# Token rows gathered inside the attention kernel, and one of two operand copies moved to ScalarE

## The diff under test

The stage `embed` and the tensor `h0` are gone. GpSimd gathers each batch's four tiles of rows straight into the stream's buffer `h`, and VectorE adds the position table there, ahead of the statistics. The clearing of `disp` becomes eight transfers of 1 MB, one for each batch, from one zeroed row of 1 KB per partition. The tile `XT` is laid into the first half of the exponentials' buffer `EX`, and ScalarE waits for `sc_ready` before it writes there again. Of the two copies of `psO` into `bT` for each tile of tokens, VectorE keeps the first (even f), and ScalarE does the second (`turned_b`), behind its cast for the next tile.

```diff
--- before.py
+++ after.py
@@ -114,51 +114,6 @@
 def rows(dram, b):
 
     return dram[bass.ds(b, 1)].rearrange("a (t p) c -> p (a t) c", p=P)
-
-
-def embed(nc, d):
-
-    with Scope(nc) as s:
-        ids = s.sb("ids", [P, B * NT], I32)
-        pe = s.sb("pe", [P, NT, C])
-        h = s.sb("h_emb", [P, B, NT, C])
-        ids_in, pe_in = s.sem("ids_in"), s.sem("pe_in")
-        got = [s.kept_sem(f"rows_in{b}") for b in range(B)]
-        blank = s.sb("blank", [P, 16 * C])
-        added, stored = s.sem("pe_added"), s.sem("h0_stored")
-        cleared, blanked = s.sem("blank_ready"), s.sem("table_blanked")
-        with nc.Block() as block:
-
-            @block.gpsimd
-            def _(pool):
-                pool.wait_ge(ids_in, 16)
-                for b in range(B):
-                    for j in range(NT):
-                        pool.indirect_dma_start(
-                            h[:, b, j, :], None, d["emb"][:, :],
-                            bass.IndirectOffsetOnAxis(ids[:, b * NT + j:b * NT + j + 1], 0)).then_inc(got[b], 16)
-
-            @block.vector
-            def _(dve):
-                nc.vector.memset(blank[:, :], 0.0).then_inc(cleared, 1)
-                dve.wait_ge(pe_in, 16)
-                for b in range(B):
-                    dve.wait_ge(got[b], 16 * NT)
-                    nc.vector.tensor_tensor(h[:, b], h[:, b], pe[:, :, :], ALU.add).then_inc(added, 1)
-
-            @block.sync
-            def _(sp):
-                sp.dma_start(ids[:, :], d["ids"]).then_inc(ids_in, 16)
-                sp.dma_start(pe[:, :, :], d["pe"].rearrange("(t p) c -> p t c", p=P)).then_inc(pe_in, 16)
-
-                sp.wait_ge(cleared, 1)
-                for i in range(4):
-                    sp.dma_start(d["disp"].rearrange("(i p r) c -> i p (r c)", i=4, p=P)[i], blank[:, :]).then_inc(blanked, 16)
-                for b in range(B):
-                    sp.wait_ge(added, b + 1)
-                    sp.dma_start(d["h0"][b].rearrange("(t p) c -> p t c", p=P), h[:, b]).then_inc(stored, 16)
-                sp.wait_ge(stored, 16 * B)
-                sp.wait_ge(blanked, 64)
 
 
 def merge_turns(batch, when, turns):
@@ -218,7 +173,6 @@
         SB = two("sb", [P, NH, 6, HD], BF16)
         AT = two("aT", [KS, NH, T], BF16)
         BT = two("bT", [KS + 3, NH, T], BF16)
-        XT = two("xT1", [P, 2, T])
         GA = SA
         OV = [a[:, :, :, :].rearrange("p h s d -> p (h s d)")[:, 0:8 * P].bitcast(F32) for a in SA]
         GT = two("gT", [KS + 3, NH, P], BF16)
@@ -237,7 +191,12 @@
         CATT = [e[:, :, :].rearrange("p q (c n) -> p (q c) n", n=T) for e in EX]
         GATE = [x[:, :, :].rearrange("p (c j) n -> p c (j n)", c=2) for x in LE]
         MIXT = [x[:, :, :].rearrange("p (c j) n -> p c (j n)", c=2) for x in GL]
+        XT = [e[:, 0, :].rearrange("p (c n) -> p c n", n=T) for e in EX]
         SC = [e[0:2 * GR, 1, 512:512 + T] for e in EX]
+        ids = s.sb("ids", [P, B * NT], I32)
+        pe_ = s.sb("pe", [P, NT, C])
+        zeros = s.sb("zeros1", [P, C])
+        ids_in, pe_in, zero_ready, blanked = s.sem("ids_in"), s.sem("pe_in"), s.sem("zero_ready"), s.sem("table_blanked")
         PSA = [s.ps(f"psA1_{k}", [P, 2, 512]) for k in range(STREAMS)]
         PSO = [s.ps(f"psO1_{k}", [P, 512]) for k in range(STREAMS)]
         PSX = [s.ps(f"psX1_{k}", [P, 512]) for k in range(STREAMS)]
@@ -275,7 +234,7 @@
                  self.ov_turned, self.o_used, self.lo_ready, self.ls_in, self.local_ready, self.cat_psum, self.cata_ready,
                  self.catd_ready, self.z_psum, self.gate_ready, self.bct_psum, self.m_ready, self.y_psum, self.h_ready,
                  self.mv2_ready, self.sd2_ready, self.x1_ready, self.x1t_psum, self.x1t_ready, self.sc_psum, self.sc_ready,
-                 self.h_out, self.x1_out, self.sc_out, self.dve_order) = [s.sem(f"{n}_1_{k}") for n in names]
+                 self.h_out, self.x1_out, self.sc_out, self.dve_order) = [(s.kept_sem if n == "h_in" else s.sem)(f"{n}_1_{k}") for n in names]
 
         class Past:
 
@@ -289,7 +248,7 @@
                  self.catd_ready, self.z_psum, self.gate_ready, self.bct_psum, self.m_ready, self.y_psum, self.h_ready,
                  self.mv2_ready, self.sd2_ready, self.x1_ready, self.x1t_psum, self.x1t_ready, self.sc_psum, self.sc_ready,
                  self.h_out, self.x1_out, self.sc_out) = [n * x for x in (
-                     16, 1, 1, NT, 1, 1, 1, 32,
+                     16 * NT, 1, 1, NT, 1, 1, 1, 32,
                      1, 1, 1, 1, 1, 1, NT,
                      NT, NT, 2 * NT + 2, 2 * NT + 2, 2 * NT, 2 * NT, 2 * NT, 2 * NT,
                      1, 1, 1, 48, NH2, NH2, NH2, NU,
@@ -303,8 +262,8 @@
         with nc.Block() as block:
             @block.sync
             def _(sp):
-                for k in range(STREAMS):
-                    sp.dma_start(H[0][k][:, :, :], rows(d["h0"], k)).then_inc(sig[k].h_in, 16)
+                sp.dma_start(ids[:, :], d["ids"]).then_inc(ids_in, 16)
+                sp.dma_start(pe_[:, :, :], d["pe"].rearrange("(t p) c -> p t c", p=P)).then_inc(pe_in, 16)
                 for o, i in [(ident[:, :], d["ident"]),
                              (convw[:, :, :, :], d["conv_w"].rearrange("(c p) t n -> p c t n", p=P)),
                              (convb[:, :], d["conv_b"].partition_broadcast(P))] + [(gp[G:2 * G, :, 0:HD], d["mem"]) for gp in GP]:
@@ -319,12 +278,6 @@
 
                 def batch(k, turn):
                     w, past, b = sig[k], Past(turn), turn * STREAMS + k
-                    if turn:
-                        yield UNIT + 5 - PERIOD
-                        if turn >= 2:
-                            sp.wait_ge(w.h_out, 16 * (turn - 1))
-                            sp.wait_ge(w.x1_ready, NT * (turn - 1))
-                        sp.dma_start(H[turn % 2][k][:, :, :], rows(d["h0"], b)).then_inc(w.h_in, 16)
                     yield CONV - 5.4
                     sp.wait_ge(w.xn_ready, past.xn_ready + NT)
                     if turn:
@@ -342,6 +295,11 @@
                     sp.wait_ge(w.lo_ready, past.lo_ready + NWIN // 2)
                     sp.dma_start(LS[k][64:128, 0:NT - 1, :], LO[k][0:64, :, :]).then_inc(w.ls_in, 16)
                     sp.dma_start(LS[k][0:64, 1:NT, :], LO[k][64:128, :, :]).then_inc(w.ls_in, 16)
+                    yield GATES + 4
+                    if turn == 0 and k == 0:
+                        sp.wait_ge(zero_ready, 1)
+                    sp.dma_start(d["disp"].rearrange("(i p r) c -> i p r c", i=B, p=P)[b], zeros[:, None, :].to_broadcast([P, NE * CAP // (B * P), C]))\
+                        .then_inc(blanked, 16)
                     yield GATES + 8
                     sp.wait_ge(w.h_ready, past.h_ready + 2)
                     sp.dma_start(rows(d["h1"], b), H[turn % 2][k][:, :, :]).then_inc(w.h_out, 16)
@@ -356,11 +314,21 @@
                     sp.wait_ge(w.h_out, 16 * TURNS)
                     sp.wait_ge(w.x1_out, 16 * TURNS)
                     sp.wait_ge(w.sc_out, 16 * TURNS)
+                sp.wait_ge(blanked, 16 * B)
 
             @block.gpsimd
             def _(pool):
+                pool.wait_ge(ids_in, 16)
+
                 def batch(k, turn):
                     w, past, sa, sb, xp, h = sig[k], Past(turn), SA[k], SB[k], XP[k], H[turn % 2][k]
+                    yield UNIT + 5 - PERIOD
+                    if turn >= 2:
+                        pool.wait_ge(w.h_out, 16 * (turn - 1))
+                        pool.wait_ge(w.x1_ready, NT * (turn - 1))
+                    for j in range(NT):
+                        i = NT * (turn * STREAMS + k) + j
+                        pool.indirect_dma_start(h[:, j, :], None, d["emb"][:, :], bass.IndirectOffsetOnAxis(ids[:, i:i + 1], 0)).then_inc(w.h_in, 16)
                     yield CONV - 3
                     pool.wait_ge(w.xn_ready, past.xn_ready + NT)
                     if turn:
@@ -384,6 +352,7 @@
 
             @block.vector
             def _(dve):
+                nc.vector.memset(zeros[:, :], 0.0).then_inc(zero_ready, 1)
                 for f in XPF + XSF + GPF:
                     nc.vector.memset(f[:, f.shape[1] - (HCOL - HV):], 0.0)
                 for xp, gp, ls, ng in zip(XP, GP, LS, NG):
@@ -404,9 +373,12 @@
 
                     yield UNIT + 18 - PERIOD
 
-                    dve.wait_ge(w.h_in, past.h_in + 16)
+                    dve.wait_ge(w.h_in, past.h_in + 16 * NT)
+                    if turn == 0:
+                        dve.wait_ge(pe_in, 16)
                     if turn >= 2:
                         dve.wait_ge(w.x1_ready, past.x1_ready - NT)
+                    order.step(nc.vector.tensor_tensor(h[:, :, :], h[:, :, :], pe_[:, :, :], ALU.add))
                     norm_stats(dve, order, h, st, mv, w.mv_ready, NT)
                     yield GATES + 1.7 - PERIOD
                     dve.wait_ge(w.sd_ready, past.sd_ready + 1)
@@ -462,8 +434,9 @@
                     split_tokens(0)
                     for f in range(2 * NT):
```

(17 more changed lines are left out.)

## What the kernel has to compute

```python
h  = emb[tokens] + pe                      # 8 x 512 tokens, 256 channels, f32
x  = layernorm(h)
# 16 heads of 16 channels. Keys, queries and values are all x.
local  = softmax attention in windows of 128 tokens, stride 64, folded with triangular weights
gt     = concat([conv1d(x, stride 4)[:64] + conv_b, memory])     # 128 global tokens
globl  = softmax(x gt^T / 4) gt
gate   = sigmoid([local, globl] @ mix_w + mix_b)
m      = gate * local + (1 - gate) * globl + broadcast_diffusion(x)
h1     = h + m @ out_w + out_b
```

## The kernel as it stood

| | |
|---|---|
| median time | 3641.94 us (3641.16 to 3643.38, 3 runs) |
| profiled execution | 3642.47 us, span 3640.7 us, granted clock 0.958 |
| TensorE busy over the span | 3267.0 us (90%) |
| VectorE, ScalarE, GpSimd busy | 1750.5 (48%), 1636.2 (45%), 484.2 us (13%) |
| 0 to 50 us (`embed`) | TensorE busy 0.00; DMA share 0.69 to 1.04 |
| 250 to 300 us (mostly turning) | TensorE 35.44, VectorE 41.52, ScalarE 27.27, GpSimd 15.22 us busy of 50; granted clock 0.83 |
| 300 to 350 us (mostly units) | TensorE 49.41, VectorE 26.25, ScalarE 37.73 us busy of 50; granted clock 0.96 |
| L441, VectorE copy psO to bT | 48 in the first 480 us, 678 ns each |
| L579, ScalarE copy psX to aT | 48 in the first 480 us, 1008 ns each |
| L455, VectorE reduction of the limit | 48 in the first 480 us, 1212 ns each |
| L593, ScalarE cast to sa | 24 in the first 480 us, 851 ns each |
| `disp_dram<-blank` | 4 transfers of 2048 KB, 15.7 us each from issue to landing |

### Profiler output for the unedited kernel

The page is one execution under the profiler, slowest core; times in us unless marked ns, Lnnn a source line. Parts: engine busy times, 40 slices in busy tenths (PEclk is TensorE's granted clock), DMA queues, the critical chain, the costliest instruction groups (busy, mean ns, idle before and its releaser), DMA issues. The chain is left out here.

```text
span 3640.7 us, 59096 instructions
## 1 busy us (share of the span) xinstructions
PE 3267.0 (90%) x22219; PEld 2133.5 (59%) x22219; DVE 1750.5 (48%) x5006; ACT 1636.2 (45%) x3844; POOL 484.2 (13%) x512
## 2 busy tenths in 40 slices
PE   1888898969999999988999999998799998599995
PEld 1757565635666666665666666665455554366663
DVE  3766666556666668754455555444334342100003
ACT  1636463526767665544555554553243423122221
POOL 4110202012121111110000000000012222211110
PEclk9999999989999999999999999999899999799997
DMA  6010101031212121214011010001211000221214
GB/s 242 23 33 23 33 23 33 12 113 47 53 46 53 50 55 49 50 43 131 13 40 40 30 39 25 28 30 33 93 25 30 18 12 12 95 73 37 78 43 150
DMA packets 155864, 187.33 MB, mean 51 GB/s; under 512 B 32617, under 2 KB 128916, under 8 KB 153536
## 3 DMA queue, kind: packets, MB, share of 16 engines
q1 hardware_dynamic: 145856, 175.02, 16.1%
q0 software_dynamic: 9728, 8.55, 0.9%
HBM read 92.38 MB, written 63.14 MB: 43 GB/s over the span
## 5 line engine op out<-in xcount | busy, mean ns | idle before, releaser
L1289 ACT ACTIVATE E<-sm,nm 128x256 f32<-128x256 f32 (+1 forms) x512 | 240.3, 472 | 248.6 <-DVE nm L1227 243.6
L1374 PE MATMUL psR<-zT,wqk 128*128 128x512 f32 x512 | 249.2, 611 | 2.7 <-ACTq L1270 2.7
L2267 POOL DMA_INDIRECT disp_dram<-x,put x64 | 63.2, 987 | 1391.3 <-DVE put L2398 1372.4
L606 ACT ACTIVATE E<-psA 128x1024 f32<-128x1024 f32 x176 | 179.2, 1027 | 71.9 <-PE psA L727 34.5
L1227 DVE CUSTOM_DVE_ANT_0 sm<-psS,mask 128x256 f32<-128x256 f32 (+1 forms) x512 | 169.5, 387 | 63.6 <-PE psS L1391 41.5
L1587 PE MATMUL psR<-uT,wkv 128*128 128x384 f32 x512 | 188.3, 496 | 2.2 <-ACT wkv L1747 2.2
L1593 PE MATMUL psR<-wkv,uT 128*128 128x512 f32 x384 | 181.7, 603 | 0.0
L1174 POOL TENSOR_TENSOR rot<-prod 128x512 f32<-128x512 f32 x64 | 81.5, 1273 | 648.7 <-DVEq L1204 648.6
L1961 ACT COPY eT<-psT 128x384 f32<-128x384 f32 x256 | 110.0, 483 | 105.3 <-PE psT L2018 105.3
L1951 ACT ACTIVATE E<-psS,nm 128x129 f32<-128x129 f32 (+1 forms) x256 | 104.5, 421 | 107.9 <-DVE nm L1892 107.9
L1391 PE MATMUL psS<-qk 64*128 64x256 f32 (+1 forms) x1024 | 132.3, 377 | 19.8 <-DMA qk<-rot 18.5
(11 more groups left out here) (403 smaller groups left out, 6969.3 us busy)
## 6 DMA issues: line engine op xcount, KB each, us to landing
qk<-rot SPq DMA_DIRECT2D x512, 64.0 KB, 2.0
h<-h_dram SPq DMA_DIRECT2D x24, 512.0 KB, 5.1
disp_dram<-blank SPq DMA_DIRECT2D x4, 2048.0 KB, 15.7
x<-x_dram SPq DMA_DIRECT2D x16, 512.0 KB, 4.4
slot_dram<-zeros SPq DMA_DIRECT2D x8, 1024.0 KB, 7.8
w_first<-ew_dram SPq DMA_DIRECT2D x8, 1024.0 KB, 6.6
xd<-disp_dram SPq DMA_DIRECT2D x8, 1024.0 KB, 4.8
w<-ew_dram SPq DMA_DIRECT2D x8, 1024.0 KB, 8.6
```

What stands on the lines that cost most here:

```text
L606: nc.scalar.activation(EX[k][:, i % 2, :], psA[:, :, :].rearrange("p q n -> p (q n)"), ACT.Exp, scale=HD ** -0.5).then_inc(w.exp_done, 1)
L1289: last = nc.scalar.activation(E[:, k, q, 2 * P - w:], sm[:, k, q, 2 * P - w:], ACT.Exp, bias=nm[:, k, q:q + 1], scale=-1.0, accum_out=rs[: ...
L1374: last = nc.tensor.matmul(ps, w, zT[:, b % 2, c, :], start=(c == 0), stop=(c == 1))
```

## Forecast, written ahead of the run

TensorE's start was taken to hang on VectorE's first reciprocal, with ScalarE limiting the turning stage. Gain 46 us at the start, copies' 4 against additions' about 4: 3642 - 46 = 3596 us, range 3581 to 3606.

## Measured

Faster: a run takes 0.92% less time than it did.

The kernel after takes 3608.30 us (median, 3607.51 to 3609.22, 4 runs) beside 3641.69 us: 33.4 us less, ratio 0.9908 with a 95% interval of 0.9894 to 0.9922. The forecast was 3596 us with a range of 3581 to 3606.

A forecast was written before the change was run, and what follows sets the result against it.

The forecast's parts named there:

- 46 us: Start of the attention stage: first reciprocal at 17.9 us against 64.96, 47 us earlier, less 1 us for weight loads.
- about 4 lost to six additions: Turning stage: six additions of 1.2 us now stand among VectorE's output copies and lose about 4 us.
- 4 us won by the copies: Turning stage: 32 copies moved from VectorE to ScalarE gain 1 us a turn at its end, 4 in all.
- The later gathers and the clearing of `disp`: Attention stage: later gathers and clearing 1 MB per batch were said to hide behind compute.
- The rows' landing: Start: eighth gather ends at 12.8 us, takes 2.2 us to land, so rows are there at 15.0 us.
- 1 us for the weight loads: Start: weights now load beside the gathers, so 1 us is taken off the 47 us gain.
- the copies delay the casts: Turning stage: ScalarE's copies may delay the casts in each period, named as the reason to land above the range.
- no gain in the period and 1 us at the end of each turn: Turning stage: ScalarE becomes the limit, so of a possible 1.36 us in each of 16 periods only 1 us a turn comes.

## Afterwards

### Why the prediction was right in direction and wrong in size

The attention stage works in four turns of two batches (two streams); a turn ends in 22 units, each with one exponential per stream. A shift is by how much earlier than before the same instruction starts.

**The main cause of the gain** was named rightly: the gathers of 32 tiles, the additions and the round trip through DRAM no longer stand ahead of the attention stage. VectorE's first reciprocal, on which TensorE's start hangs, came at 64.96 us before and comes at 20.94 us after, 44.0 us earlier. The forecast said 46 us. With the copies of `psO` all back on VectorE and the rest of the change kept, the ratio was 0.9909 beside 0.9908, and with the copies alone 0.9995, so the gain in the time comes from this half. What followed of the 44.0 was 33.4 us, and most of the missing 12.6 us has another place: of the 42.6 us that are left at the first exponential, the attention stage gives back a further 8, net of what the copies win.

**The step that failed: "about 4 lost to six additions".** The forecast set 4 us won by the copies against 4 us lost by the additions of the position table in turns 1 to 3, and so put all copies and additions of the turns together at zero. The six additions cost some 10 to 12 us. With the additions of turns 1 to 3 left out, and nothing else, the kernel took 3599.3 instead of 3608.3 us and the next stage began 12.4 us earlier, 10.2 of it won at the second stream's twentieth exponentials. In two executions of the kernel after, that exponential lost 3.7 us against before in each of turns 0 to 2, of which up to 1.3 us came back right behind it. With two additions of 1.2 us per turn, more than their whole length was lost. The reason is their place. VectorE runs them with the statistics of both streams in one block, ahead of two output copies for which TensorE waits; the block grew from 3.43 to 5.95 us, and TensorE's wait behind it from 2.20 to 4.72 us. That is 2.5 us. The other 1.2 us go with the clock: after the longer wait the granted clock stood at 0.50 (1.2 GHz) for the next 5.2 us and 16 matmuls took 1.08 us instead of 0.65, where before they still ran at the full clock, which fell 1.4 us after the wait, for 3.4 us. The Trainium skill, page "TensorE: Matmul & The Clock Gate", section "What's actually happening", says that the gate goes by how busy the engine has been of late, with half rate when idle and full rate when busy; the profile rows agree in direction: the clock was at 0.50 at this place in all twelve cases with a wait of 4.72 us (four kernels), and in seven of twelve with a wait of 2.20 us. The row that would have given the answer was in the profile of before: TensorE's wait of 2.20 us that ended with the copy behind the statistics, in a stretch whose average (VectorE busy for 32.15 us from 150 to 200 us) looked like slack. Setting the additions some four and two stages ahead of the statistics, each alone in front of a pair of copies, brought the block back to 3.43 us and the whole to 3600.5 us, a ratio of 0.9878 instead of 0.9908; the additions then cost 1 us a turn in their new places and under 2 us in all. So it was mainly their position and not their work.

The later gathers and the clearing of `disp`, which the forecast let hide behind compute, did hide: with only the additions left out the shift was 44.2 us at turn 0's first exponential and 47.3 at the next stage's first load.

**The rows' landing, mis-sized by 2.0 us.** The forecast let the eighth gather end at 12.8 us and land 2.2 us later, as the last gather of the kernel before did beside one store of 512 KB, and allowed 1 us for the weight loads. The gather itself took 1.68 us instead of 0.96, and the landing 4.4 us (13.53 to 17.95), so the rows were there 3.0 us later than 15.0, where 1 was allowed. In the five executions with the weight loads beside it the landing took 4.1 to 4.8 us. With the later weight loads held until the rows were in, the rows were there 1.8 us after the issue (13.47 to 15.25), so it was these loads that delayed them.

**A term that was left out.** The loads now come early enough for GpSimd's addition of `outb` to run beside VectorE's normalising of the second batch: four instructions that took 1.67 us before took 3.74 us. All of that is in one of them: it started with GpSimd's addition (23.24 and 23.23), ended just after it (25.72 and 25.56), and took 2.48 us instead of 0.40. Once the loads were held back the addition began after the normalising, which then took 1.67 us again, though the loads now ran beside it. The Trainium skill, page "GPSIMD Engine Reference", section "1. Specifications", says that GpSimd shares its SBUF interfaces with VectorE and names contention with VectorE instructions in a two-port mode or with two SBUF inputs; the 3.74 us against 1.67 agree that the two get in each other's way; which of the two conditions was met no run shows. Holding the loads made the first split 5.9 us earlier and the time 3604.3 us (ratio 0.9894), of which 3.6 us could be seen at the start of the next stage. The missing 2 us are most likely scatter between executions and no loss: beside a second execution of the kernel after it was 4.1 us at the first split and 4.2 at the next stage. That is 2.1 us for the landing and 2.0 for the normalising.

**The copies were judged about right.** The forecast gave them 4 us. In the traces the next stage began 3.7 us earlier with the copies moved alone on the kernel before, and 3.8 us later with only the copies taken back, one execution each, where two executions of one kernel differed by 0.6 us. What the forecast named as a reason to land above 3606 us, that the copies delay the casts, is therefore not why it did. ScalarE takes over as the limit: in turn 3 of the kernel after VectorE waits for ScalarE's cast ahead of the second stream's split, behind the moved copy. ScalarE, then VectorE, in that stretch:

```profile
588.46 1.00 ACT L564 COPY bT<-psO 96x1024 bf16<-96x1024 bf16 x1
589.36 1.01 ACT L552 COPY aT<-psX 96x1024 bf16<-96x1024 bf16 x1
590.26 0.85 ACT L571 CAST sa<-xp 128x768 bf16<-128x768 f32 x1
```

```profile
591.15 0.49 DVE L406 TENSOR_TENSOR r<-xp,sa 128x256 f32<-128x256 f32 x1 [0.81 <-ACT sa L571]
...
592.48 2.35 DVE L427 TENSOR_REDUCE mx<-psA 128x8 f32<-128x1024 f32 x2
...
599.91 1.23 DVE L427 TENSOR_REDUCE mx<-psA 128x8 f32<-128x1024 f32 x1 [1.63 <-PE psA L668]
```

The two inner periods of that turn fall from 9.65 and 9.88 to 9.26 and 9.27 us, not by 1.36 each, since 0.81 us of it is now a wait for the cast; the forecast had expected no gain in the period and 1 us at the end of each turn. (In turns 1 and 2 the first period fell to 9.27 us, the second was 10.54 and 9.90. Of the sixteen periods that the forecast put at 9.8 us four, each turn's last, are about 7.) The end of this turn gained nothing of its own: VectorE waits 1.63 us for a last bound, and the piece from the third tile's first reduction to the fourth's (the last tile) takes 7.43 us instead of 6.91. By the marks the turning stage wins 0.8 to 1.3 us in turns 1 to 3 and loses 0.4 in turn 0, 2.8 us in all, and the first four exponentials of each stream give back 0.3 to 1.1 us in turns 1 to 3. With the copies moved and nothing else the kernel took 3641.5 us beside 3643.5, ratio 0.9995 (0.9986 to 1.0004), which the times can't tell from nothing; in the profiled execution the stages behind took 5.1 us longer (2885.1 against 2880.1 us) and hid the gain.

**The sum again, from marks:** 44.0 at the first reciprocal, less 1.4 up to the first exponential of turn 0 (42.6); less 11.6 in the four turns' units (3.4, 4.1, 3.0 and 1.1); plus 3.2 in the turning stages of turns 1 to 3 (1.1, 1.3, 0.8); that leaves 34.3 at the last exponential (to within rounding), and 35.0 at the end of the profiled executions, whose spans differ a little more than the medians do (33.4). Beside the forecast's 46 that is 2.0 us lost at the landing, 1.4 up to the first exponential, and 8.3 in the turns, where the forecast had zero.

### What to carry to other kernels

An engine that is half idle in a stretch can still have one block in it that another engine waits for. Before work is added to a stage, look for the wait that ends with that engine's instruction there, and put the new work away from it, in separate pieces. When a leading stage is cut away, the loads of the next one come beside what is left of it, so price the remaining transfers with company, and ask which idle engine wakes early and collides.

### What the runs showed of the hardware

- A wait of TensorE of 2.2 us did not always cost clock. At the same place in the units, with the same instructions behind it, seven of twelve such waits (four kernels) had a spell at 0.50 (1.2 GHz) during or after them, of 3.4 or 6.8 us, and five had none. All twelve waits of 4.72 us (four kernels) had one. With the copies alone the units of turns 0 to 2 took 63.8, 62.5 and 66.3 us in one execution, so the same code can differ by up to 4 us a turn.
- Four VectorE instructions of 128 x 256 floats with scalars per partition took 3.74 us instead of 1.67 beside a GpSimd addition of two tensors, while the GpSimd addition took 2.33 us, as ever; the whole delay fell on the one instruction that started with it (2.48 us instead of 0.40), in all five executions in which they met.
- One gather of 128 rows of 1 KB cost GpSimd 0.95 us and 0.30 us to the next. The eighth took 1.57 to 1.76 us in the four executions in which it began during VectorE's addition of the position table, and 0.95 in the two in which it began before it. Its landing took 1.8 us once no weight loads ran beside it (one execution), and 4.1 to 4.8 us beside them (five).
